# Linear-attention block on eight cores: the bounds of the weights are taken over partitions by a TensorE transpose, and 17 row groups are split while the others load

## Chip, cores and metric

One Trainium2 chip. The program runs on all 8 cores, each on one image of the batch of 8, with nothing shared between them. The metric is the device time of the slowest core in microseconds (us).

## The reference

The input x is 8 x 256 x 128 x 128 (batch, channels, rows, columns), f32. For each image, in short:

```python
xn = _gn(x)                                # group norm, 32 groups of 8 channels
xs = tokens(xn)                            # [n = 16384, c = 256]
q, k = proj(xs + pos, Wq, bq), proj(xs + pos, Wk, bk)
v = proj(xs, Wv, bv)                       # 8 heads of 32 channels
k, v = layer_norm(k) * gK + bK, layer_norm(v) * gV + bV      # over the 32 of a head
scores = einsum('bhnd,bhne->bhde', k, v) / n
out = einsum('bhnd,bhde->bhne', q, scores)
out = layer_norm(2 * out) * g_ln + b_ln    # over the 256 channels
x = x + from_tokens(out)
```

`pos` is a sine embedding: 128 channels that depend on the row, 128 on the column.

## The kernel before, in words

**The image and its groups.** The 16 MB image of a core stays in SBUF: 128 partitions, two halves of the channels (c = 0, 1), 32 groups of 4 rows (512 pixels). A group and half that is normalised is split into two f16 parts, `hi` (the rounded value) and `lo` (the rest), which overwrite the group's f32 values; three f16 matmuls then make a product of f32 quality.

**Opening.** SyncE loads weights and constants, then the image in 32 loads of 2 groups (line 345), the first channels' 16 first; a load waits for the landing of the one 8 before it. VectorE takes statistics of every group with `half_stats` (line 401), 64 tiles of 128x512. In between it does three other things. `bounds` (line 439) takes maxima of weights and gains along the free dimension. `inverse_bounds` (line 444) waits for GpSimd's `bounds_ready`. `group_mean` (407), `group_var` (413 to 418) and `group_scale` (424 to 430) close a half with a short exchange with TensorE (1033, 1037) and ScalarE (691); for c = 0 it ends with `rowshift`. The sums over the 8 channels of a group norm group are matmuls.

**Scales.** The f16 parts of the weights are scaled by a bound. GpSimd builds `lmat` and `lvt` (880 to 884), waits for the maxima, takes their maximum over the 128 partitions (`partition_all_reduce`, 886), works out the bound in steps of one to six columns (887 to 895), lets VectorE take reciprocals (444), and ends with `scales_ready` (903). ScalarE then scales and splits the weights and fills tables (670 to 686); its queue must be through with them before it takes `group_std(0)` (691).

**Early groups.** Once `rowshift` is there (c = 0 is closed), the first EARLY = 12 groups of c = 0 are normalised and split while c = 1 still loads: ScalarE normalises (700, four instructions a group) and casts `hi` (714), GpSimd subtracts for `lo` (`early_low`, 923). Every fourth of the 12 groups is normalised by VectorE (`early_normalise`, 458), which stands between two loads' statistics at the places of DVE_EARLY_AT. The normalised group lies in one of U0R = 4 buffers, so group g waits for `lo` of group g - 4. TensorE projects the first three pairs' c = 0 part (1043 to 1045). `keep_clock` (1028) issues matmuls whose results nobody reads: 6 from tile 61 of the statistics on, 3 and 7 more around the second `group_mean`.

**Phase 1.** 32 groups of two pairs of tiles (a pair is 2 x 128 pixels). The work of each engine is an order written out by hand in `phase1_group`. For each pair TensorE projects k and v (12 matmuls) and, four pairs later, adds up the scores (1075, in f16 parts 1066). VectorE evacuates (483), sums squares (512), takes reciprocals (517) and, once a group, splits k (`low_k`, 499). ScalarE squares (754), takes roots (779), normalises and casts c = 1 (721, 743), and normalises LATE = 3 tiles a group of the c = 0 groups that weren't done early (700); when a group is complete it casts it (714) and VectorE subtracts for `lo` (`late_low`, 473). GpSimd scales (937, 943, 949), and subtracts (927, 956). A kv buffer comes free for pair p when the scores of pair p - 4 are added; TensorE may be three pairs ahead of VectorE's evacuation.

**Mix and phase 2.** The scores become one 256 x 256 matrix (562 to 573). Phase 2 reads `hi` and `lo` again, projects, takes the layer norm, transposes back and adds x. The change leaves both alone.

**The order of a late group:**

```python
def late_tiles(g):
    tiles = [(EARLY + k // GTILES, k % GTILES) for k in range(LATE * g, LATE * (g + 1))]
    return [(n, t) for n, t in tiles if n < GROUPS]
# VectorE, in phase1_group(g), between sum_squares(p - 1) and inverse_std(p - 1):
if late_group(g - 1) is not None:
    late_low(late_group(g - 1))
```

## Time and profile before

| | |
|---|---|
| time, median of 3 runs (lowest to highest) | 445.48 us (445.08 to 446.26) |
| span of the profiled execution, slowest core (core 6) | 443.4 us |
| spans of the 8 cores | 437.8 to 443.4 us |
| busy: TensorE, VectorE, ScalarE, GpSimd | 80%, 84%, 73%, 68% |
| opening, until the first evacuation of phase 1 | 0 to 86 us |
| phase 1 and mix, until the first output tile | 86 to 322 us |
| phase 2 | 322 to 443 us |

The span runs from the first to the last instruction of the slowest core. The profiled execution has no time of its own beside it: what is measured around the span is the difference to the median, 2.1 us. "Busy" is a share of the span and averages over stages that have different limits, so the stages are read one at a time. PE is TensorE, DVE VectorE, ACT ScalarE, POOL GpSimd, SP SyncE. In a timeline a line may merge several like instructions (x8); the number in brackets is the idle time of that engine just before, with what ended it. "issue" there means that the trace shows nothing that the engine waited for.

### The profile page before, as it was taken

How to read it: one execution, taken by the hardware profiler on the slowest of the kernel's cores; microseconds unless marked ns; L12 is line 12 of the kernel's file. 1: busy time of each engine (PE TensorE's matmuls, PEld its weight loads, DVE VectorE, ACT ScalarE, POOL GpSimd, SP SyncE). 2: the span in 40 equal slices, each digit the busy share in tenths (PEclk: the TensorE clock that was granted, in tenths of full speed). 3: DMA queues.
4: the chain of work that ended last, by engine and by line, in shares of the span. 5: the costliest groups of instructions: out<-in, count | busy, mean ns of one | idle time of the engine just before them, and what ended most of it. 6: DMA issues, size and time to landing. Idle time of an engine off the chain costs nothing.

```text
span 443.4 us, 6998 instructions; the slowest of 8 cores (437.8 to 443.4 us)
## 1 busy us (share of the span) xinstructions
PE 353.5 (80%) x2420; PEld 241.9 (55%) x2420; DVE 374.6 (84%) x740; ACT 322.6 (73%) x639; POOL 303.1 (68%) x240
## 2 busy tenths in 40 slices
PE   3400233998898998989999989899799999999982
PEld 3400111454454554545454545455689999999971
DVE  0802999689999999999999999999488888888885
ACT  1001589398898888898889888674249999999993
POOL 2302436468998989999989899997206776666665
PEclk9855558799999999999999999999999999999997
DMA  7999970032221212121212222233256999999955
GB/s 216 303 317 321 334 256 1 1 92 68 71 79 60 92 48 91 48 92 49 91 47 94 63 77 73 66 88 99 95 143 217 302 292 302 306 300 314 292 196 189
DMA packets 39443, 68.58 MB, mean 155 GB/s; under 512 B 2128, under 2 KB 18512, under 8 KB 39408
## 3 DMA queue, kind: packets, MB, share of 16 engines
q1 hardware_dynamic: 39360, 68.01, 48.4%
q8 instruction: 19, 0.31, 0.3%
q14 instruction: 16, 0.13, 0.1%
q0 software_dynamic: 48, 0.13, 0.1%
HBM read 51.23 MB, written 16.90 MB: 154 GB/s over the span
## 4 chain that ended last, share of the span: by engine, by line
DVE 45%; ACT 24%; issue 15%; PE 11%; DMA 2%; POOL 1%; SPq 0%; DVEq 0%; ACTq 0%; POOLq 0%
DVE kv L483 13%; ACT sq L827 9%; ACT kv L837 9%; DVE ssum L512 9%; DVE kv L499 8%; DVE stats L401 4%; DVE rstd L517 3%; ACT u L700 3%; DMA x_image<-x_dram 2%; DVE x_image L473 2%; PE ps L1075 2%; PE ps L1045 2%; PE ps L1043 2%; PE ps L1044 2%; ACT ostd L824 2%
## 5 line engine op out<-in xcount | busy, mean ns | idle before, releaser
L1043 PE MATMUL ps<-wkv_hi,x_image 128*128 128x496 f16 x256 | 96.2, 376 | 6.2 <-POOL x_image L923 6.2
L1045 PE MATMUL ps<-wkv_hi,x_image 128*128 128x496 f16 x256 | 96.1, 375 | 0.0
L1044 PE MATMUL ps<-wkv_lo,x_image 128*128 128x496 f16 x256 | 96.1, 375 | 0.0
L965 POOL TENSOR_TENSOR x_image<-x_image,kv 128x1024 f32<-128x1024 f32 (+1 forms) x27 | 62.9, 2330 | 27.9 <-ACT kv L837 21.2
L949 POOL TENSOR_TENSOR kv<-kv,rstd 128x992 f32<-128x992 f32 (+1 forms) x35 | 76.3, 2181 | 6.7 <-DVE rstd L517 6.7
L483 DVE TENSOR_TENSOR kv<-ps,kvtab 128x992 f32<-128x992 f32 x63 | 72.6, 1153 | 3.7 <-PE ps L1075 2.2
L512 DVE TENSOR_REDUCE ssum<-sq 128x32 f32<-128x992 f32 x63 | 73.8, 1172 | 0.0
L937 POOL TENSOR_TENSOR sq<-kv,rstd 128x496 f32<-128x496 f32 x58 | 58.0, 1022 | 19.6 <-DVE rstd L517 19.6
L1104 PE MATMUL ps<-m_hi,x_image 128*128 128x256 f16 x256 | 69.8, 273 | 0.2 <-DVE m_lo L573 0.2
L1106 PE MATMUL ps<-m_hi,x_image 128*128 128x256 f16 x256 | 69.8, 273 | 0.0
L1105 PE MATMUL ps<-m_lo,x_image 128*128 128x256 f16 x256 | 69.8, 273 | 0.0
L754 ACT ACTIVATE sq<-kv 128x992 f32<-128x992 f32 x63 | 61.2, 1014 | 2.0 <-DVE kv L483 2.0
L827 ACT ACTIVATE sq<-sq,orstd 128x256 f32<-128x256 f32 x126 | 53.8, 497 | 7.8 <-DVE orstd L602 7.8
L700 ACT ACTIVATE u<-x_image,rowshift,grstd 128x128 f32<-128x128 f32 x116 | 48.3, 482 | 0.9 <-DVE rowshift L430 0.9
L401 DVE BATCH_NORM_STATS2 stats<-x_image 128x6 f32<-128x512 f32 x64 | 39.0, 677 | 11.3 <-DMA x_image<-x_dram 11.3
L594 DVE BATCH_NORM_STATS2 obn<-sq 128x6 f32<-128x256 f32 x128 | 44.6, 411 | 0.0
L837 ACT ACTIVATE kv<-ps,cst 128x512 f32<-128x512 f32 x62 | 44.2, 761 | 0.0
L589 DVE TENSOR_TENSOR sq<-ps,otab 128x512 f32<-128x512 f32 x64 | 41.3, 681 | 1.9 <-PE ps L1106 1.9
L1045 PEld LDWEIGHTS ps<-wkv_hi,x_image 128*128 128x128 f16 x256 | 25.2, 98 | 29.0 <-issue 1.0
L1043 PEld LDWEIGHTS ps<-wkv_hi,x_image 128*128 128x128 f16 x256 | 25.3, 99 | 28.6 <-issue 7.1
L1075 PEld LDWEIGHTS ps<-kv 128*128 128x128 f32 x280 | 36.4, 191 | 7.2 <-POOL kv L949 2.5
L1075 PE MATMUL ps<-kv 128*128 128x128 f32 x280 | 37.3, 276 | 2.2 <-POOL kv L949 1.6
(135 smaller groups left out, 626.4 us busy)
## 6 DMA issues: line engine op xcount, KB each, us to landing
x_image<-x_dram SPq DMA_DIRECT2D x60, 512.0 KB, 10.8
kvtab<-vrow_dram SPq DMA_DIRECT2D x32, 496.0 KB, 4.1
y_dram<-x_image SPq DMA_DIRECT2D x27, 512.0 KB, 4.9
kvtab<-x_dram SPq DMA_DIRECT2D x4, 512.0 KB, 4.2
y_dram<-kvtab SPq DMA_DIRECT2D x4, 512.0 KB, 4.8
kv<-wkv_dram SPq DMA_DIRECT2D x1, 512.0 KB, 5.7
y_dram<-x_image SPq DMA_DIRECT2D x2, 256.0 KB, 2.1
cst<-kept_dram SPq DMA_DIRECT2D x1, 489.5 KB, 7.5
```

Of the source, the lines that this page charges most:

```text
L483: dve.tensor_tensor(kept_places(kv[q][:]), heads(kv_ps[p % KVPS]), heads(kvtab[g % 2][:, 2 * h:2 * h + 2, 0:KV]), ALU.add).then_inc(kv_eva ...
L512: dve.tensor_reduce(ssum[:, p % KVR, :], squares(p)[:].rearrange("p (h d) -> p h d", d=DK)[:, :, 0:NR], AX.X, ALU.add).then_inc(summed, 1)
L827: ins = act.activation(z[i][:, t, :], z[i][:, t, :], ACT.Copy, scale=orstd[:, i, t:t + 1])
L837: ins = act.activation(wout[i][:, c, :], t_ps[i][:, c, :], ACT.Identity, bias=cols[:, 4, c:c + 1], scale=cols[:, 3, c:c + 1])
L949: pool.tensor_tensor(places, places, r.unsqueeze(len(places.shape) - 1).broadcast_to(list(places.shape)), ALU.mult).then_inc(scaled, 1)
L1043: pe.matmul(out, hi(c, g)[:, px], wkv_hi[:, c, :], start=c == 0, stop=False)
L1044: pe.matmul(out, hi(c, g)[:, px], wkv_lo[:, c, :], start=False, stop=False)
L1045: return pe.matmul(out, lo(c, g)[:, px], wkv_hi[:, c, :], start=False, stop=c == CH - 1)
L1075: mm = pe.matmul(s_ps[j], kv[q][:, t, C + j * P:C + (j + 1) * P], kv[q][:, t, j * P:(j + 1) * P], start=False, stop=False, skip_group_chec ...
L1104: pe.matmul(out, hi(c, g)[:, px], m_hi[:, c, :], start=c == 0, stop=False)
L1105: pe.matmul(out, hi(c, g)[:, px], m_lo[:, c, :], start=False, stop=False)
L1106: mm = pe.matmul(out, lo(c, g)[:, px], m_hi[:, c, :], start=False, stop=c == CH - 1)
```

## The change

- The maximum over partitions is no longer taken by GpSimd. TensorE transposes the 128x6 maxima into PSUM (6x128); VectorE takes the maximum along the free dimension (6x1) and multiplies a 6x6 identity by it; TensorE multiplies by ones (6x128), which puts the six maxima on all partitions; VectorE clamps them into the place that GpSimd wrote. VectorE's two pieces stand behind the statistics of load 2 and of load 3; TensorE's stand ahead of the two groups of `lmat` matmuls. `inverse_bounds` stands behind load 7, not behind load 5.
- EARLY is 17, not 12; odd groups of them (8) are normalised by VectorE, at eight places between statistics. LATE is 2, not 3, tiles a phase 1 group.
- ScalarE's first instruction is a Sqrt of one column, behind a wait for the memset of eps.

```diff
@@ -59,10 +59,9 @@
 LGROUPS = 2
 LOADS = CH * GROUPS // LGROUPS
 LQ = 8
-EARLY = 12
-LATE = 3
-DVE_EARLY = 4
-DVE_EARLY_AT = (2, 9, 13)
+EARLY = 17
+LATE = 2
+DVE_EARLY_AT = (2, 4, 5, 7, 9, 10, 12, 14)
 U0R = 4
 U1R = 3
 SPLITS = (PAIRS - 6) // 2
@@ -137,7 +136,8 @@
         eps = sb("eps", [P, 3])
         small = sb("small", [P, 32])
         maxes = sb("maxes", [P, 6])
-        max_all = sb("max_all", [P, 6])
+        max_one = sb("max_one", [6, 1])
+        max_diag = sb("max_diag", [6, 6])
         zero16 = sb("zero16", [P, P], F16)
         mmean = sb("mmean", [P, 4])
         spacer = sb("spacer", [P, 1])
@@ -155,6 +155,7 @@
         lone_gv = sq[0][:, 256:512].rearrange("p (j d) -> p j d", j=CH)
         kvpos = u1[0][:, 0:KV]
         qcol = sq[2][:, 0:CH * W].rearrange("p (j w) -> p j w", j=CH)
+        ones = sq[2][0:6, 256:256 + P]
         vrow = sq[0][:, 512:512 + KN]


@@ -190,6 +191,8 @@
         gn_ps = ps[:, 4, 0:2 * CH]
         turned_ps = ps[:, 0:2, 0:KV]
         bias_ps = ps[:, 7, 0:KV]
+        maxes_t = ps[0:6, 3, 0:P]
+        spread_ps = ps[:, 3, P:P + 6]
         lv_ps = ps[:, 4, 0:CH * (P + 1)].rearrange("p (j d) -> p j d", j=CH)

         def heads(a):
@@ -258,6 +261,11 @@
         ql_ready = sem("ql_ready")
         qcol_ready = sem("qcol_ready")
         bounds_ready = sem("bounds_ready")
+        eps_set = sem("eps_set")
+        maxes_turned = sem("maxes_turned")
+        max_found = sem("max_found")
+        max_spread = sem("max_spread")
+        max_ready = sem("max_ready")
         wkv_ready = sem("wkv_ready")
         vrow_ready = sem("vrow_ready")
         lmat_ready = sem("lmat_ready")
@@ -439,6 +447,16 @@
                     ins = dve.tensor_reduce(maxes[:, i:i + 1], src, AX.XY, ALU.max, apply_absolute_value=True)
                 ins.then_inc(setup_dve, 1)

+            def over_partitions():
+                dve.wait_ge(maxes_turned, 1)
+                dve.tensor_reduce(max_one[:], maxes_t, AX.X, ALU.max).then_inc(max_found, 1)
+                dve.wait_ge(max_found, 1)
+                dve.tensor_scalar(max_diag[:], ident[0:6, 0:6], max_one[:], None, ALU.mult).then_inc(max_found, 1)
+
+            def keep_bounds():
+                dve.wait_ge(max_spread, 1)
+                dve.tensor_scalar(small[:, 8:14], spread_ps, 1e-12, None, ALU.max).then_inc(max_ready, 1)
+
             def inverse_bounds():
                 dve.wait_ge(bounds_ready, 1)
                 dve.reciprocal(small[:, 20:22], small[:, 18:20]).then_inc(setup_dve, 1)
@@ -626,9 +644,13 @@

             half_stats(0, range(0, 2))
             bounds()
-            half_stats(0, range(2, 6))
+            half_stats(0, range(2, 3))
+            over_partitions()
+            half_stats(0, range(3, 4))
+            keep_bounds()
+            half_stats(0, range(4, 8))
             inverse_bounds()
-            half_stats(0, range(6, GROUPS // LGROUPS))
+            half_stats(0, range(8, GROUPS // LGROUPS))
             group_mean(0)
             half_stats(1, range(0, 1))
             group_var(0)
@@ -637,7 +659,7 @@
             for i in range(2, GROUPS // LGROUPS):
                 half_stats(1, range(i, i + 1))
                 if i in DVE_EARLY_AT:
-                    early_normalise(DVE_EARLY * (DVE_EARLY_AT.index(i) + 1) - 1)
+                    early_normalise(2 * DVE_EARLY_AT.index(i) + 1)
             group_mean(1)
             group_var(1)
             group_scale(1)
@@ -661,6 +683,8 @@
         @block.scalar
         def _(act):

+            act.wait_ge(eps_set, 1)
+            act.activation(gstd[:, 0:1], eps[:, 0:1], ACT.Sqrt)
             act.wait_ge(setup_pe, 1)
             for j in range(CH):
                 ins = act.activation(qcol[:, j, :], ps[:, 2, C + j * P:C + (j + 1) * P], ACT.Identity, bias=cols[:, 2, j:j + 1])
@@ -703,14 +727,14 @@
                         ins.then_inc(u0_act, 1)

             def on_dve(g):
-                return g < EARLY and g % DVE_EARLY == DVE_EARLY - 1
+                return g < EARLY and g % 2 == 1

             def high_first(g):

                 if on_dve(g):
-                    act.wait_ge(u0_dve, g // DVE_EARLY + 1)
+                    act.wait_ge(u0_dve, g // 2 + 1)
                 else:
-                    act.wait_ge(u0_act, g + 1 - min(g, EARLY) // DVE_EARLY)
+                    act.wait_ge(u0_act, g + 1 - min(g, EARLY) // 2)
                 act.copy(hi(0, g), u0[g % U0R][:]).then_inc(hi0_ready, 1)

             def normalise_second(g):
@@ -871,7 +895,8 @@
                 pool.wait_ge(setup_pool, step[0])

             pool.memset(zero16[:], 0.0)
-            pool.memset(eps[:, 0:1], EPS)
+            pool.memset(eps[:, 0:1], EPS).then_inc(eps_set, 1)
+            pool.memset(ones, 1.0).then_inc(eps_set, 1)
             pool.wait_ge(kept_loaded, 16)
             pool.wait_ge(setup_loaded, 16)

@@ -882,9 +907,7 @@
             link(ins)
             pool.tensor_tensor(lmat, lmat, lone_g, ALU.add)
             pool.tensor_tensor(lvt, lvt, lone_gv, ALU.add).then_inc(lmat_ready, 1)
-            pool.wait_ge(setup_dve, 1)
-            link(pool.partition_all_reduce(max_all[:], maxes[:], P, bass.bass_isa.ReduceOp.max))
-            link(pool.tensor_scalar(small[:, 8:14], max_all[:], 1e-12, None, ALU.max))
+            pool.wait_ge(max_ready, 1)

             r = float(DK) ** 0.5
             link(pool.tensor_scalar(small[:, 16:17], small[:, 10:11], r, small[:, 11:12], ALU.mult, ALU.add))
@@ -1008,6 +1031,11 @@
             for j in range(CH):
                 mm = pe.matmul(ps[:, 2, C + j * P:C + (j + 1) * P], wqt[:, j * P:(j + 1) * P], pos, start=True, stop=True)
             mm.then_inc(setup_pe, 1)
+            pe.wait_ge(setup_dve, 1)
+            pe.transpose(maxes_t, maxes[:], ident).then_inc(maxes_turned, 1)
+            pe.wait_ge(eps_set, 2)
+            pe.wait_ge(max_found, 2)
+            pe.matmul(spread_ps, ones, max_diag[:], start=True, stop=True).then_inc(max_spread, 1)

             pe.wait_ge(lmat_ready, 1)
             pe.wait_ge(qcol_ready, 1)
```

## Rows read from the trace of the kernel before

**Rows 1.** The page of the slowest core: its head, and TensorE's granted clock in 40 slices

```profile
span 443.4 us, 6998 instructions; the slowest of 8 cores (437.8 to 443.4 us)
...
PEclk9855558799999999999999999999999999999997
```

**Rows 2.** The longest waits of the first 86 us: engine, line, releaser, total, times, longest

```profile
DVE small L444 <- POOL small L895: 20.6, 1, 20.6
```

**Rows 3.** Timeline of the opening: start us, us, engine, line, work, idle before

```profile
15.68 4.98 DVE L401 BATCH_NORM_STATS2 stats<-x_image 128x6 f32<-128x512 f32 x8
...
24.39 0.40 POOL L886 PARTITION_ALL_REDUCE max_all<-maxes  x1 [8.92 <-issue]
39.21 0.26 POOL L887 TENSOR_SCALAR small<-max_all 128x6 f32<-128x6 f32 x1 [14.42 <-issue]
...
41.22 0.17 DVE L444 RECIPROCAL small<-small 128x2 f32<-128x2 f32 x1 [20.56 <-POOL small L895]
...
42.95 1.09 ACT L670 ACTIVATE kv<-ps,small 128x992 f32<-128x992 f32 x1 [29.42 <-POOL eps L903]
...
50.97 1.28 ACT L691 ACT_TABLE_LOAD   x1
...
53.29 1.02 DVE L407 BATCH_NORM_AGGREGATE mv<-stats 128x2 f32<-128x192 f32 x1
...
57.44 0.28 DVE L430 TENSOR_SCALAR rowshift<-cst,gshift 128x128 f32<-128x128 f32 x1
...
59.49 8.40 DVE L401 BATCH_NORM_STATS2 stats<-x_image 128x6 f32<-128x512 f32 x14
...
77.23 1.02 DVE L407 BATCH_NORM_AGGREGATE mv<-stats 128x2 f32<-128x192 f32 x1
```

**Rows 4.** SyncE's load issues: one of them, then all 32, then the last one's landing

```profile
37.35 0.33 SPq L345 DMA_DIRECT2D x_image<-x_dram  x1
...
L345 SPq DMA_DIRECT2D x_image<-x_dram x32: 327/328/977, 2.1 to 50.2; - x32
...
DMA to landing us min/median/max: 12.9/12.9/12.9
```

**Rows 5.** Timeline of the early groups: VectorE's, ScalarE's and GpSimd's pieces of one group

```profile
58.84 0.73 DVE L458 SCALAR_TENSOR_TENSOR u<-x_image,grstd,rowshift 128x512 f32<-128x512 f32 x1
...
63.94 1.64 ACT L700 ACTIVATE u<-x_image,rowshift,grstd 128x128 f32<-128x128 f32 x4
...
65.49 0.60 ACT L714 CAST x_image<-u 128x512 f16<-128x512 f32 x1
...
66.17 1.16 POOL L923 TENSOR_TENSOR x_image<-u,x_image 128x512 f16<-128x512 f32 x1 [0.31 <-ACT x_image L714]
```

**Rows 6.** Phase 1, timeline of VectorE: starts of phase groups, and one late_low (L473)

```profile
102.29 1.17 DVE L483 TENSOR_TENSOR kv<-ps,kvtab 128x992 f32<-128x992 f32 x1
...
145.95 1.18 DVE L483 TENSOR_TENSOR kv<-ps,kvtab 128x992 f32<-128x992 f32 x1
...
152.97 1.19 DVE L483 TENSOR_TENSOR kv<-ps,kvtab 128x992 f32<-128x992 f32 x1 [0.24 <-PE ps L1075]
...
156.48 1.25 DVE L473 TENSOR_TENSOR x_image<-u,x_image 128x512 f16<-128x512 f32 x1
...
160.04 1.18 DVE L483 TENSOR_TENSOR kv<-ps,kvtab 128x992 f32<-128x992 f32 x1
...
303.40 1.19 DVE L483 TENSOR_TENSOR kv<-ps,kvtab 128x992 f32<-128x992 f32 x1 [0.25 <-PE ps L1075]
```

**Rows 7.** All cores and the second statistics end of core 7 (first and last start)

```profile
core 7: 437.8 us, clock 0.940
...
L407 DVE BATCH_NORM_AGGREGATE mv<-stats x2: 1017/1017/1017, 48.4 to 72.4; 128x2 f32<-128x192 f32 x2
```

**Rows 8.** TensorE: seven dummy matmuls of the opening, and busy times of eight phase groups

```profile
80.88 3.05 PE L1028 MATMUL ps<-wkv_hi 128*128 128x496 f16 x7
...
144.00:202.00 58.00, 52.48 (x323) 29.60 (x322) 56.74 (x63) 50.55 (x96) 52.26 (x41) 1.00 0.23 71
```

## Prediction

> **What bounds the kernel now.** I read the page first, then the longest waits of the opening, then its timeline, SyncE's issues, VectorE's timeline in phase 1, and last the cores beside each other. The page's head gives a span of 443.4 us for the slowest core [rows 1]. The median of the runs is 445.48, so what lies around the span is about 2.1 us, and I add the same after.
>
> In the opening VectorE must take statistics of 64 tiles of the image before the second channels' mean exists. Its longest wait there is not for data but for GpSimd's scale chain: 20.6 us at the reciprocal of line 444 [rows 2]. The timeline shows why. The maxima are ready when VectorE goes back to statistics at 15.68. GpSimd's reduction over partitions is recorded at 24.39 for 0.40 us, but its next instruction starts only at 39.21; the gap is put down to "issue", so no other engine holds it. From 15.7 to 39.2, 23.5 us pass for six numbers, and line 444 runs at 41.22 [rows 3]. In that time loads go on landing: SyncE issues load n once load n-8 has landed, so its issue at 37.35 (the 24th) says that load 15, the last of the first channels, had landed. The last load is issued at 50.2 and lands 12.9 later, at 63.1 [rows 4]. VectorE has by then a backlog: it starts the first aggregate at 53.29 and the second at 77.23, 14 us after the last byte [rows 3]. So the opening is held by the reduction, then by VectorE, not by the loads.
>
> The cores confirm it. Core 7 starts its second aggregate at 72.4 and has a span of 437.8, so 365.4 us follow [rows 7]; on the slowest core 443.4 - 77.23 = 366.2 follow [rows 1, 3]. The cores differ by when the opening ends, hardly by what comes behind it. A microsecond taken off the opening is a microsecond off the span.
>
> In phase 1 VectorE is busy for 56.74 of 58.0 us, TensorE for 52.48, GpSimd for 52.26 [rows 8]. VectorE is the bound, so each late_low (line 473, 1.25 us [rows 6]) taken off it should show.
>
> **The change, part by part.**
>
> The new reduction: a transpose, a VectorE maximum of 6x128, a 6x6 product, a matmul with ones, a VectorE maximum of 128x6. The trace has none of them. The nearest rows are small: line 444 takes 0.17, the first tensor_scalar after the reduction 0.26 [rows 3]. I take 0.2 for each on VectorE and 0.5 for each on TensorE. They interleave with statistics that are 0.60 a tile (14 in 8.40 [rows 3]). Maxima at 15.7; load 2's two tiles until 16.9; maximum and product until 17.3; load 3's tiles until 18.5; keep_bounds until 18.7. GpSimd's chain then takes the 2.0 us that lie between 39.21 and 41.22, so bounds_ready comes at 20.7. Line 444 now stands behind loads 4 to 7, which VectorE finishes at about 24.5 (two tiles behind each landing, one load in some 1.7 us). The second half of GpSimd's chain, 41.22 to 42.95, ends at 26.3, against 42.95 before. TensorE is in order, so the two lmat groups wait behind the spreading matmul and end about 2 us later, at 21; ScalarE wants them only after 28. From the scales to the end of ScalarE's setup work 42.95 to 50.97 passed, 8.0 us [rows 3], so it is done at 34.3. It is first needed for the group's deviation at about 42. The slack of over 7 us is the cover for my unknown prices: had the new path cost nothing or 7 us more, the end would not move. The upper bound is the 23.5 of the reduction that it replaces, and that is a rival below.
>
> The Sqrt ahead of everything on ScalarE: 0.3 us and a table load moved to the start, beside loads that nobody has yet. The table load at 50.97 (1.28 [rows 3]) goes; ScalarE waited behind it anyway. Cost and gain nothing. The two memsets on GpSimd lie before 9 us, where it waits for a load: nothing.
>
> First aggregate: load 15 lands at 37.35, its two tiles end at 38.6. From the aggregate at 53.29 to rowshift's end at 57.72 it took 4.4 us with two loads' tiles in between [rows 3]. So rowshift is ready at 43.1, not 57.7: 14.6 earlier.
>
> Second aggregate: behind rowshift come 14 loads' 28 tiles at 0.60, 16.8 us, and now eight early normalisations instead of three, at 0.65 apart (58.84 to 59.49 [rows 3, 5]), 5.2 us. VectorE is through at 43.1 + 22.0 = 65.1. The loads alone would allow 63.1 + 1.2 = 64.3, so both limits nearly meet, and VectorE's is the later one. The five added normalisations cost 3.3 us there, of which the loads would take back all but 0.8.
>
> Does the loop around the four u0 buffers hold it up? VectorE's group g waits for GpSimd's lo of g-4. ScalarE needs 1.55 for one group's normalisation and 0.51 for a cast [rows 5]; two groups are one normalisation and two casts, 2.6 us. Starting at 43.1 it casts group 1 by 47.3, group 15 by 65.5 and group 16 by 66.0. GpSimd is 1.16 behind each cast [rows 5]. VectorE's group 5 comes up at 49.2 and lo(1) is there at 48.5; group 15 comes up at 63.3, lo(11) at 61.5. The smallest margin is 0.7, so no stall. ScalarE's next duty, the second deviation, comes 3.8 behind the second aggregate, at 69: free. GpSimd's last early lo ends near 67.2, before low_second of about 71.5.
>
> The vrow store leaves earlier, and SyncE's first two table loads go out directly behind the last image load, on the same queue. They can't be ahead of it. I take nothing; were they to share its bandwidth, 1 MB more would be 3 us.
>
> So the second aggregate starts at 65.1 and not at 77.23: **12.1 us**. The stretch from there to phase 1 is unchanged.
>
> Phase 1: late_low is done 15 times, not 20, in every second group instead of three of four. A group without one behind a group with one took 145.95 to 152.97, 7.02; one with, behind one without, 152.97 to 160.04, 7.07 [rows 6]. That is the whole new pattern. Groups 3 to 30 took 303.40 - 102.29 = 201.1 before [rows 6]; 14 such pairs take 14 x 14.09 = 197.3. Gain **3.8**. ScalarE has two late tiles a group, not three; in group 0, where VectorE waits for it, this gives one tile, 1.55/4 = **0.4**. In return the margin at the end is gone: group 31's late_low now stands in group 30. It ends 4.76 behind that group's start (156.48 + 1.25 - 152.97 [rows 6]). Only then may TensorE project pair 62: 12 matmuls at half of the 3.05/7 that seven take at the lower clock, 2.6, and the scores behind them, which VectorE's buffer waits for; 52.48 busy for 16 pairs is 3.3 a pair [rows 8], with the scores. 4.8 + 3.3 + 0.1 = 8.2 against the 7.0 at which VectorE would be there: a new wait of **1.2**. Phase 1 gives 3.0 net. Its bounds are nothing and 5 x 1.25 = 6.3, if every removed late_low counted in full.
>
> Sum on the profiled core: 443.4 - 12.1 - 3.0 = 428.3. The slowest core will be another, since now the landings and not the reduction set the order; behind the second aggregate the two cores differed by 0.8, which I add: 429.1. With 2.1 around it, **431.2 us**.
>
> **The rivals.**
>
> Phase 1 gives nothing. GpSimd is busy for 52.26 of 58 and TensorE for 52.48 [rows 8]; if their loop sets the pace of the lighter groups, the three go: 434.2. Against it: the two transitions that I sum are measured, waits included. Chance 0.12.
>
> The clock comes back late. TensorE idles from its early projections (over by about 53 now) until tile 61 of the statistics, near 62.7, longer than before. The row of granted clocks shows it low in slices 3 to 6 and half back in the next ones [rows 1], and the dummies at 80.88 still ran 0.4 apart [rows 8]. If the clock rises some 3 us later against the work than before, a dozen projections run at 0.42 instead of 0.21: 2.5 more, 433.7. Chance 0.10.
>
> The hold stays. If what takes 23.5 us isn't the reduction but something that GpSimd's queue meets there in any case, the scales come at 42.95 as before. Then rowshift is at 57.7, the second aggregate at 57.7 + 22.0 = 79.7, 2.5 later than now, and phase 1 gives back 3.0: 445.0. For it: the reduction's own record is 0.40, the rest "issue" [rows 3]. Against it: no other GpSimd instruction in these rows has such a gap. Chance 0.05. The Trainium skill, GPSIMD Engine Reference, section "When to use GPSIMD", names GpSimd as the engine for reductions over the partition dimension and counts them among what only it can do; by that rule taking this one away gains nothing in the opening and the time would be this rival's. The trace disagrees as far as it goes: 23.5 us for 128x6 is worse than any detour whose parts I could name.
>
> Slower than before: TensorE stays at the lower clock when phase 1 begins. There its 52.48 busy in 58 [rows 8] would be 105: 13.1 us a group in place of 7.05, 6.1 lost with each. The gain of 14.3 is gone after 2.3 groups, and the kernel measurably slower from 2.6. The low spell in the opening lasts four slices, 44 us [rows 1]; one as long here is 3.4 groups, 20 us, and 451. For it: more idle time ahead of the dummies. Against it: the same 16 dummies raised the clock before, and phase 1 itself is denser work. Chance 0.03.
>
> **How the numbers follow.** The forecast has 0.70; its own range is 429.5 to 433, from the bounds of phase 1 and the landing of the last load (a microsecond between cores). The rivals have 0.12, 0.10, 0.05 and 0.03. From 428.5 to 435.0 all but the last two and some tails are held. Below the forecast lie a full 6.3 in phase 1 (427.9); above it two of the misses together (436.7). About 0.3%, 1.3 us, can be told from no change. Faster: the first three cases, 0.92, and a little of the fourth: 0.93. Same: most of the fourth, 0.04. Slower: 0.03.
>
> **What would show it.** Line 444 near 24.6 without a wait of 20 us; rowshift near 43; the second aggregate at 65 on most cores, with VectorE never idle for long between; no partition reduction on GpSimd; in phase 1 groups of 7.0 and 7.1 in turn, 15 late_lows, and one wait of about a microsecond at the evacuation of pair 62. I am wrong if the second aggregate comes after 67 (waits at line 458, or later landings), if phase 1 is no shorter, or if projections stand 0.4 apart in phase 1.

## The result and the profile after

The changed kernel takes 0.9727 of the time of the one before, 95% interval 0.9697 to 0.9756: from 446.1 us (the median of the runs beside it) to about 433.5 (433.03 and 434.01 in the two runs that the ratio rests on; 433.65 at the median when it was run again beside an experiment). The forecast was 431.2, so it is faster as forecast, and 2.3 us are missing. 433.5 lies within the 428.5 to 435.0 that the forecast and its nearest rivals were to cover together, but 0.5 above the forecast's own range of 429.5 to 433. In the execution whose trace stands here four of the eight cores ran at a lower TensorE clock that doesn't come from the kernel; I read core 6, which did not, as did cores 0, 1 and 7.

The cores' spans and clocks, of the changed kernel:

```profile
core 1: 430.9 us, clock 0.935
...
core 6: 431.6 us, clock 0.935
```

Against core 6 of before, 443.4 us, that is 11.8 less. The opening, core 6, changed kernel (start us, us, engine, line, work):

```profile
16.20 0.27 PE L1035 MATMUL ps<-cst,maxes 128*6 128x128 f32 x1 [4.63 <-DVE maxes L447]
17.25 0.26 DVE L452 TENSOR_REDUCE max_one<-ps 6x1 f32<-6x128 f32 x1
17.55 0.22 DVE L454 TENSOR_SCALAR max_diag<-cst,max_one 6x6 f32<-6x6 f32 x1
...
17.91 0.56 PE L1038 MATMUL ps<-max_diag,sq 6*128 6x6 f32 x2 [1.44 <-DVE max_diag L454]
...
18.88 0.13 DVE L458 TENSOR_SCALAR small<-ps 128x6 f32<-128x6 f32 x1
...
24.34 0.15 DVE L462 RECIPROCAL small<-small 128x2 f32<-128x2 f32 x1
...
26.05 1.09 ACT L694 ACTIVATE kv<-ps,small 128x992 f32<-128x992 f32 x1 [13.82 <-POOL eps L926]
...
37.98 1.02 DVE L415 BATCH_NORM_AGGREGATE mv<-stats 128x2 f32<-128x192 f32 x1
...
41.34 0.26 ACT L715 ACTIVATE gstd<-ps,eps 128x1 f32<-128x1 f32 x1 [7.29 <-PE ps L1065]
...
42.15 0.29 DVE L438 TENSOR_SCALAR rowshift<-cst,gshift 128x128 f32<-128x128 f32 x1
...
46.58 0.73 DVE L476 SCALAR_TENSOR_TENSOR u<-x_image,grstd,rowshift 128x512 f32<-128x512 f32 x1
...
48.42 1.56 DVE L476 SCALAR_TENSOR_TENSOR u<-x_image,grstd,rowshift 128x512 f32<-128x512 f32 x1
```

The six maxima leave VectorE at 16.1; the transpose is at 16.20, VectorE's two pieces at 17.25 and 17.55, the spreading matmuls at 17.91, and the bounds are in place at 18.88 + 0.13. What took 23.5 us takes 2.9: the five pieces are 1.4 of it, and 1.2 is spent behind two loads' statistics (0.8 ahead of the maximum, 0.4 ahead of the clamp). The reciprocal is at 24.34 (41.22 in [rows 3]), the scales are used at 26.05 (42.95), the first aggregate starts at 37.98 (53.29), rowshift ends at 42.44 (57.72). Up to here the forecast was 24.5, 26.3, 38.6 and 43.1.

Then comes what I had not costed. The early normalisation at line 476 takes 0.73 at 46.58 and 1.56 at 48.42. The second half of the first channels' groups, same view, and GpSimd's instruction at that time in a narrower window of it:

```profile
62.09 1.15 POOL L946 TENSOR_TENSOR x_image<-u,x_image 128x512 f16<-128x512 f32 x1
62.30 1.48 DVE L476 SCALAR_TENSOR_TENSOR u<-x_image,grstd,rowshift 128x512 f32<-128x512 f32 x1
```

GpSimd subtracts from 62.09 to 63.24; VectorE's instruction is on record from 62.30 to 63.78, 0.54 past GpSimd's end, of the 0.73 that the whole instruction takes undisturbed. So it did most of its work only when GpSimd was through. Grouped, eight of them (columns: busy us in all, mean ns of one):

```profile
L476 DVE SCALAR_TENSOR_TENSOR u<-x_image,grstd,rowshift 128x512 f32<-128x512 f32 x8 | 10.0, 1254 | 0.0
```

10.0 us, where three took 2.2 before and eight at 0.73 would be 5.8. The second aggregate and the first evacuation of phase 1:

```profile
68.57 1.02 DVE L415 BATCH_NORM_AGGREGATE mv<-stats 128x2 f32<-128x192 f32 x1
...
76.71 2.29 DVE L501 TENSOR_TENSOR kv<-ps,kvtab 128x992 f32<-128x992 f32 x2 [1.65 <-PE ps L1073]
...
92.75 1.18 DVE L501 TENSOR_TENSOR kv<-ps,kvtab 128x992 f32<-128x992 f32 x1
...
99.77 1.19 DVE L501 TENSOR_TENSOR kv<-ps,kvtab 128x992 f32<-128x992 f32 x1 [0.24 <-PE ps L1103]
```

The aggregate starts at 68.57, against 77.23 in [rows 3] and a forecast of 65.1. On the eight cores it starts at 67.1 to 68.9, and at 66.9 to 68.2 in a later execution of the same kernel. The prediction had named a start after 67 as a sign of being wrong. The first evacuation follows at 76.71, and from 92.75 to 99.77 one of phase 1's lighter groups takes 7.02. The end of phase 1:

```profile
283.02 1.19 DVE L501 TENSOR_TENSOR kv<-ps,kvtab 128x992 f32<-128x992 f32 x1 [0.24 <-PE ps L1103]
...
291.54 1.19 DVE L501 TENSOR_TENSOR kv<-ps,kvtab 128x992 f32<-128x992 f32 x1 [1.37 <-PE ps L1103]
```

VectorE waits 1.37 us for TensorE in front of the evacuation of pair 62, the new wait of the forecast, and this group takes 8.5 us, not 7.1.

In sum, core 6 of both kernels:

| stretch | before | after | difference | forecast |
|---|---|---|---|---|
| start to second aggregate | 77.23 | 68.57 | -8.7 | -12.1 |
| to the first evacuation of phase 1 | 8.6 | 8.1 | -0.5 | 0 |
| phase 1, first evacuation to that of pair 62 | 217.5 | 214.8 | -2.7 | -3.0 |
| the rest | 140.0 | 140.1 | 0 | 0 |
| span | 443.4 | 431.6 | -11.8 | -15.1 |

So 3.3 us are missing on this core, and only 2.3 in the time. The forecast had added 0.8 for another core becoming the slowest, and 2.1 for what lies around the span; in the two runs the slowest span is 431.3 and 432.2, and the time is 1.7 and 1.8 above it. Together these two terms were 1.0 us too generous and hid part of the miss, by luck.

### The profile page after: what moved, and what is told of

Its sections match the earlier page's. It is cut to its first block, busy times and chain, and to the rows that moved or that the text cites. A ratio compares the mean times of both kernels' runs of the same rounds, so it can differ in the third digit from the quotient of the medians.

```text
span 453.2 us, 6992 instructions; the slowest of 8 cores (430.9 to 453.2 us)
## 1 busy us (share of the span) xinstructions
PE 379.0 (84%) x2423; PEld 258.6 (57%) x2423; DVE 379.6 (84%) x743; ACT 318.6 (70%) x619; POOL 309.0 (68%) x244
## 4 chain that ended last, share of the span: by engine, by line
PE 46%; DVE 38%; DMA 7%; issue 5%; SPq 1%; ACT 1%; POOL 1%; DVEq 0%; ACTq 0%; POOLq 0%
DVE kv L501 11%; DVE kv L517 8%; PE ps L1132 7%; PE ps L1134 7%; PE ps L1133 7%; PE ps L1150 7%; DMA x_image<-x_dram 7%; DVE ssum L530 6%; DVE stats L409 4%; PE ps L1103 3%; PE ps L1071 3%; PE ps L1073 3%; PE ps L1072 3%; DVE rstd L535 3%; DVE u L476 2%
## 5 line engine op out<-in xcount | busy, mean ns | idle before, releaser
L1132 PE MATMUL ps<-m_hi,x_image 128*128 128x256 f16 x256 | 78.2, 306 | 0.0
L1133 PE MATMUL ps<-m_lo,x_image 128*128 128x256 f16 x256 | 78.2, 306 | 0.0
L1134 PE MATMUL ps<-m_hi,x_image 128*128 128x256 f16 x256 | 78.2, 306 | 0.0
L960 POOL TENSOR_TENSOR sq<-kv,rstd 128x496 f32<-128x496 f32 x58 | 58.0, 1022 | 16.1 <-DVE rstd L535 16.1
L607 DVE TENSOR_TENSOR sq<-ps,otab 128x512 f32<-128x512 f32 x64 | 44.2, 691 | 18.4 <-PE ps L1150 13.2
L409 DVE BATCH_NORM_STATS2 stats<-x_image 128x6 f32<-128x512 f32 x64 | 40.3, 678 | 15.2 <-DMA x_image<-x_dram 15.2
L1150 PE MATMUL ps<-cst,sq 128*128 128x128 f32 x256 | 39.9, 309 | 2.6 <-ACT sq L851 2.6
L724 ACT ACTIVATE u<-x_image,rowshift,grstd 128x128 f32<-128x128 f32 x96 | 41.1, 483 | 0.9 <-DVE rowshift L438 0.9
```

Of the source, the lines that this page charges most:

```text
L1132: pe.matmul(out, hi(c, g)[:, px], m_hi[:, c, :], start=c == 0, stop=False)
L1133: pe.matmul(out, hi(c, g)[:, px], m_lo[:, c, :], start=False, stop=False)
L1134: mm = pe.matmul(out, lo(c, g)[:, px], m_hi[:, c, :], start=False, stop=c == CH - 1)
L1150: mm = pe.transpose(t_ps[i][:, c, t * W:(t + 1) * W], z[i][:, t, c * P:(c + 1) * P], ident)
```

## Experiments

Theory: the reduction over partitions held the opening; with it gone the opening is bound by VectorE, whose early normalisation reads two tensors from SBUF and cannot run beside an instruction of GpSimd. The rivals were that the hold belongs to something else in GpSimd's queue, and that the longer pieces come from the loads, from a hidden wait, or from any work beside GpSimd.

**The old reduction in the changed kernel.**

```diff
-            pool.wait_ge(max_ready, 1)
+            pool.wait_ge(setup_dve, 1)
+            link(pool.partition_all_reduce(max_all[:], maxes[:], P, bass.bass_isa.ReduceOp.max))
+            link(pool.tensor_scalar(small[:, 8:14], max_all[:], 1e-12, None, ALU.max))
```

and without the pieces on TensorE and VectorE.

> The changed kernel with GpSimd's own reduction over partitions put back; early groups, late tiles and the Sqrt at the start stay. Theory (the reduction held the opening, and VectorE's eight early normalisations are each lengthened from 0.73 to about 1.45 us while GpSimd subtracts beside them): line 444's reciprocal is back at 36 to 41 us, rowshift at 57.7 on the slowest core, the second aggregate 26.2 later at 83.9, phase 1 2.7 shorter: about 449.5 us, ratio 1.008 to the kernel before. Rival A (the hold isn't the reduction's own): the reciprocal comes near 24 here too, time as the changed kernel, 433.5. Rival B (the lengthening belongs to the image loads that still land, not to GpSimd): with the loads over by 63, the pieces after 63 are 0.73 again, second aggregate about 80 to 81, 446.

Measured: 447.56 us, ratio 1.0033 (1.0009 to 1.0056). The reciprocal is back at 36.6 to 41.2, so rival A is out: the hold is the reduction's. The kernel is slightly slower than before (0.3%), as the rest of the change then costs more in the opening than it gives in phase 1. Core 6, VectorE:

```profile
68.65 1.48 DVE L465 SCALAR_TENSOR_TENSOR u<-x_image,grstd,rowshift 128x512 f32<-128x512 f32 x1
...
74.87 1.48 DVE L465 SCALAR_TENSOR_TENSOR u<-x_image,grstd,rowshift 128x512 f32<-128x512 f32 x1
...
78.65 1.24 DVE L465 SCALAR_TENSOR_TENSOR u<-x_image,grstd,rowshift 128x512 f32<-128x512 f32 x1
...
81.13 1.02 DVE L414 BATCH_NORM_AGGREGATE mv<-stats 128x2 f32<-128x192 f32 x1
```

The pieces take 1.48 and 1.24 at the same places as in the changed kernel, at 68 to 80 us, when the last load had landed at 64.7: rival B is out too. My figure was 1.9 too high, in the main because the reciprocal stands behind load 7 here and not behind load 5: the first aggregate follows it by 9.7 us, not by 12.1.

**The new reduction alone.**

```diff
-EARLY = 17
-LATE = 2
-DVE_EARLY_AT = (2, 4, 5, 7, 9, 10, 12, 14)
+EARLY = 12
+LATE = 3
+DVE_EARLY = 4
+DVE_EARLY_AT = (2, 9, 13)
```

> The new reduction with the old early groups (12, three of them on VectorE) and LATE = 3. Theory: the reduction alone moves rowshift to 42.4; VectorE then needs 16.8 for 28 tiles and 2 to 4.5 for three normalisations, so it is waiting for loads at the end and the second aggregate starts at the floor of the last landing plus 1.3, 64.5 to 65.5; phase 1 as before. Span 443.4 - 12.3 - 0.5 = 430.6, time about 432.4, that is 1 us FASTER than the whole change (433.5): what 17 groups give in phase 1 (2.7) is less than what they cost in the opening (3.5). Rival: if the stretch behind the second aggregate is what the early groups shorten, this kernel is 2.7 slower than the change, 436.

Measured: 432.59 us (432.49 to 432.7), ratio 0.9712 (0.9684 to 0.974). The slowest core:

```profile
56.80 2.54 DVE L410 BATCH_NORM_STATS2 stats<-x_image 128x6 f32<-128x512 f32 x4 [0.68 <-DMA x_image<-x_dram]
59.84 1.29 DVE L410 BATCH_NORM_STATS2 stats<-x_image 128x6 f32<-128x512 f32 x2 [0.49 <-DMA x_image<-x_dram]
61.04 1.70 DVE L477 SCALAR_TENSOR_TENSOR u<-x_image,grstd,rowshift 128x512 f32<-128x512 f32 x1
...
65.17 1.02 DVE L416 BATCH_NORM_AGGREGATE mv<-stats 128x2 f32<-128x192 f32 x1
```

VectorE waits for loads at 56.80 and 59.84 and starts the second aggregate at 65.17 (63.2 to 65.2 on the eight cores). The last load of this core was issued at 49.9 and landed 12.7 later, at 62.6; with 1.3 for its statistics the landings alone would allow 63.9. So here too the lengthened early normalisation (1.70 at 61.04) costs about a microsecond. But it is one (on six of the eight cores none), where the change has six on every core. This one part (with the Sqrt at ScalarE's start, which stays in) gives all of the gain. To compare it with the whole change, both ran once more on one chip.

> The changed kernel once more, beside the one with the new reduction alone on the same chip. Spans of the profiled cores 430.2 to 432.2 as before, 433.4 us. With VectorE held up by GpSimd in its early normalisations, it should be slower than the reduction alone by 0.5 to 1.5 us.

> The new reduction with 12 early groups and LATE = 3, on the same chip as the changed kernel: 432.6 us, 0.5 to 1.5 below it. Rival: the two are the same within 0.3, and what the 17 groups cost in the opening they give back in phase 1.

Measured: the change 433.65 us (433.37 to 433.89), ratio 0.9729 (0.97 to 0.9759); the reduction alone 432.75 (432.1 to 433.15), ratio 0.971 (0.968 to 0.974). The intervals overlap, as both carry the scatter of the kernel before, but the times of the two don't: the 17 groups cost 0.9 us net in this form.

**Row shifts in PSUM.** The second tensor of VectorE's early normalisation comes from PSUM.

```diff
+        rows_ps = ps[:, 4, 384:384 + P // 2 + 16]
...
+                    dve.tensor_scalar(rows_ps, pos[:, 0:P // 2 + 16], gshift[:, i], None, ALU.add).then_inc(rows_copied, 1)
...
-                dve.wait_ge(gn_dve, 8)
-                rows = rowshift[:, g * GTILES:(g + 1) * GTILES]
+                dve.wait_ge(rows_copied, 1)
+                rows = rows_ps[:, g * GTILES:(g + 1) * GTILES]
```

> The changed kernel, but VectorE's early normalisation reads its second tensor (the row shifts) from a copy in PSUM, so only one of its inputs is in SBUF. Theory (contention of a VectorE instruction that reads two tensors from SBUF with a GpSimd instruction at the same time): each piece takes 0.7 to 0.8 us instead of 1.24 to 1.56 beside GpSimd's subtraction, second aggregate at 64.9 to 65.3 instead of 68.6, time about 430.0. Rival A (GpSimd beside it lengthens any VectorE instruction of this size): pieces stay near 1.4, time 433.5. Rival B (the record holds a hidden wait for a buffer): pieces stay near 1.4 as well, or idle time appears in front of them.

Measured: 430.65 us (430.06 to 431.37), ratio 0.967 (0.9643 to 0.9696). VectorE's groups of the opening, slowest core:

```profile
L479 DVE SCALAR_TENSOR_TENSOR u<-x_image,grstd,ps 128x512 f32<-128x512 f32 x8 | 5.8, 730 | 0.0
```

Eight in 5.8 us, 730 ns each, with GpSimd's subtractions beside them as before. Both rivals are out: in this form it is the second read from SBUF. With the rows in PSUM the 17 groups do pay, as this kernel is 1.9 us below the reduction alone in the same session (432.59). The reduction alone with its three pieces reading from PSUM was not run, so how much of these 1.9 the groups give is open. The same core's timeline shows what is late next:

```profile
62.68 1.29 DVE L411 BATCH_NORM_STATS2 stats<-x_image 128x6 f32<-128x512 f32 x2 [1.26 <-DMA x_image<-x_dram]
...
65.85 1.02 DVE L417 BATCH_NORM_AGGREGATE mv<-stats 128x2 f32<-128x192 f32 x1
```

VectorE waits 1.26 for a load: the landings are the bound again, up to the last piece that stands behind it.

**Row by row.** Four instructions of 128 columns with two scalars per partition, one tensor only.

```diff
-                dve.scalar_tensor_tensor(u0[g % U0R][:].rearrange("p (r w) -> p r w", w=W), ...
+                for t in range(GTILES):
+                    row, px = g * GTILES + t, slice(t * W, (t + 1) * W)
+                    ins = dve.tensor_scalar(u0[g % U0R][:, px], xr[:, 0, g, px], grstd[:, 0:1], rowshift[:, row:row + 1],
+                                            ALU.mult, ALU.add)
+                ins.then_inc(u0_dve, 1)
```

> The changed kernel, but VectorE normalises an early group in four instructions of 128 columns with the row shift as a per-partition scalar, so there is no second tensor. Theory (two SBUF inputs are the cause): no lengthening, four pieces at about 0.2 each, 0.8 to 0.9 a group, second aggregate at 65.3 to 66, time about 430.7. Rival A (any VectorE instruction is lengthened beside GpSimd): about 1.4 a group, time 433.5. If this faster one-tensor form locks GpSimd out instead, GpSimd's subtractions go from 1.15 to 1.3 or more, without cost for the end.

Measured: 439.12 us, ratio 0.9857 (0.9828 to 0.9886), 5.5 above the change's 433.65. My theory as it stood ("two SBUF inputs") is too narrow. Slowest core; first a group with GpSimd idle, then one beside it:

```profile
43.56 1.10 DVE L477 TENSOR_SCALAR u<-x_image,grstd,rowshift 128x128 f32<-128x128 f32 x4
...
46.96 2.82 DVE L477 TENSOR_SCALAR u<-x_image,grstd,rowshift 128x128 f32<-128x128 f32 x4
```

and the two pairs that overlap, each in the timeline of a narrow window:

```profile
46.92 1.15 POOL L946 TENSOR_TENSOR x_image<-u,x_image 128x512 f16<-128x512 f32 x1 [0.90 <-ACT x_image L738]
...
46.96 1.20 DVE L477 TENSOR_SCALAR u<-x_image,grstd,rowshift 128x128 f32<-128x128 f32 x1
...
48.03 1.15 POOL L946 TENSOR_TENSOR x_image<-u,x_image 128x512 f16<-128x512 f32 x1
...
48.08 1.19 DVE L477 TENSOR_SCALAR u<-x_image,grstd,rowshift 128x128 f32<-128x128 f32 x1
```

Undisturbed, four take 1.10, so the price of 0.8 to 0.9 that I had expected was too low as well. Beside GpSimd the first of 128 columns takes 1.20, to 48.16; GpSimd began 0.04 earlier and ends at 48.07. The second, at 48.08, is caught by the next subtraction (48.03) and takes 1.19; the last two, with GpSimd idle, take 0.59 together. A group cut into four can be caught more than once: 2.82. GpSimd lost nothing (two in 2.27, as with the rows in PSUM). So this one-tensor form is shut out as well.

The Trainium skill, page SBUF — State Buffer, section "Who interferes with whom", has the rule: VectorE and GpSimd share one pair of ports; a VectorE instruction with two SBUF inputs (beside a GpSimd instruction that reads SBUF), or a copy or tensor_scalar in a two-port mode, contends for it, and whoever holds it keeps it for a whole instruction. The traces agree in each of the three forms: 1.24 to 1.56 with two SBUF inputs, 1.20 for 128 columns of tensor_scalar, 0.73 with the second input in PSUM. That the tensor_scalar ran in a two-port mode I infer from the page, no row says it.

**The hold taken apart.** The reduction of before issued twice:

```diff
+            link(pool.partition_all_reduce(max_again[:], maxes[:], P, bass.bass_isa.ReduceOp.max))
-            link(pool.partition_all_reduce(max_all[:], maxes[:], P, bass.bass_isa.ReduceOp.max))
+            link(pool.partition_all_reduce(max_all[:], max_again[:], P, bass.bass_isa.ReduceOp.max))
```

> The kernel before with GpSimd's reduction over partitions issued twice in a row, the second over the first one's result; nothing else. It splits the 23.5 us. Theory A (8.6 us of it, ahead of the record, are paid at the first use only, 14.8 are each reduction's own): the reciprocal of line 444 comes 14.8 later than the 36 to 41 of before, at 51 to 56, and with VectorE's backlog all behind it moves alike, about 460.5 us. Theory B (each use pays all): 23.5 later, about 469. Rival (one-off start-up of GpSimd is nearly all, the reduction itself is short as its 0.40 us record says): the reciprocal moves by under 2 us, 446 to 448.

Measured, in one run: 447.61 us, within the 443.78 to 447.71 of the kernel before beside it; the reciprocal is at 36.5 to 42.9 on the eight cores. GpSimd on the slowest core:

```profile
25.82 0.40 POOL L887 PARTITION_ALL_REDUCE max_again<-maxes  x1 [10.08 <-issue]
26.31 0.37 POOL L888 PARTITION_ALL_REDUCE max_all<-max_again  x1
40.84 0.26 POOL L889 TENSOR_SCALAR small<-max_all 128x6 f32<-128x6 f32 x1 [14.16 <-issue]
```

The second reduction follows the first by 0.49 us and the gaps on both sides are like those of [rows 3] (8.92 and 14.42): theories A and B are wrong, the reduction itself is short. I then took the 23 us for a start-up and started one early:

```diff
             pool.memset(eps[:, 0:1], EPS)
+            link(pool.memset(warm[:], 0.0))
+            link(pool.partition_all_reduce(warm_all[:], warm[:], P, bass.bass_isa.ReduceOp.max))
```

> The kernel before with one more reduction over partitions, of a zeroed tile, as GpSimd's third instruction of work, at about 1 us; the real one stays where it was. Issued twice in a row it cost no more than once, so some 22 of the 23.5 us are a start-up. Theory A (paid once in an execution, at the first use): GpSimd is held until about 24, then does its 5.7 us of preparation, and the real reduction takes 0.5 to 1: reciprocal of line 444 near 33 on the slowest cores instead of 41, everything behind it 6 to 8 earlier, about 439 us. Theory B (paid at each change from GpSimd's ordinary instructions to this one): held twice, reciprocal at 54 to 56, about 460 us. Theory C (the start-up runs beside GpSimd's other work, or is shorter where the image isn't loading): reciprocal at 24 to 30, 432 to 436 us.

Measured: 461.82 us (460.25 to 462.37), ratio 1.0332 (1.0271 to 1.0393). Slowest core, GpSimd:

```profile
13.08 0.40 POOL L878 PARTITION_ALL_REDUCE warm_all<-warm  x1 [12.05 <-issue]
24.34 0.61 POOL L884 TENSOR_SCALAR sq<-kvtab,cst 128x128 f32<-128x128 f32 x1 [10.87 <-issue]
...
29.80 0.72 POOL L888 TENSOR_TENSOR sq<-sq 128x256 f32<-128x256 f32 x1
43.50 0.40 POOL L890 PARTITION_ALL_REDUCE max_all<-maxes  x1 [12.99 <-issue]
56.29 0.26 POOL L891 TENSOR_SCALAR small<-max_all 128x6 f32<-128x6 f32 x1 [12.39 <-issue]
```

Theory B: it is paid each time that GpSimd goes over from its ordinary instructions to this one (12.1 from 1.0 to 13.08, and 13.0 ahead of 43.50) and again when it goes back (10.9 and 12.4). The reciprocal comes at 51.4 to 58.3. In what form it is paid, these rows don't show; the record says "issue".

**Fewer groups on VectorE.** Every fourth of the 17, with VectorE's places at loads 3, 6, 10 and 13 (`DVE_EARLY_AT`); `DVE_EARLY` is 4:

```diff
-                return g < EARLY and g % 2 == 1
+                return g < EARLY and g % DVE_EARLY == DVE_EARLY - 1
```

> The changed kernel, but only every fourth of the 17 early groups (four, not eight) is normalised by VectorE, ScalarE takes thirteen. Theory (ScalarE's chain then bounds): 13 x 1.55 + 17 x 0.51 = 28.8 behind rowshift's 42.4, so ScalarE is free at 71.3 or later; the second aggregate starts with the loads at about 65 and its deviation (2.8 behind) waits 3.3 for ScalarE; the first evacuation is at 76.5 as in the changed kernel, 433.5 us. Rival (ScalarE's casts overlap better than they add): 431.5.

Measured: 434.68 us (433.3 to 435.3), ratio 0.9752 (0.97 to 0.9805). Slowest core:

```profile
65.12 0.75 DVE L477 SCALAR_TENSOR_TENSOR u<-x_image,grstd,rowshift 128x512 f32<-128x512 f32 x1 [2.40 <-POOL x_image L947]
...
68.30 1.02 DVE L416 BATCH_NORM_AGGREGATE mv<-stats 128x2 f32<-128x192 f32 x1
```

Against the change the times can't be told apart (0.9697 to 0.9756). The second aggregate isn't back at 65: it is at 67.3 to 68.9 on the eight cores, as late as in the change. ScalarE does bound, but not where I had put it, and the forecast of 433.5 came near by another way: VectorE's own piece waits 2.40 us for a buffer (GpSimd's lo, behind ScalarE's casts), the statistics stand behind it, and the second aggregate moves to 68.30. ScalarE ends its last early casts at 71.1 and takes the deviation at 71.48, so there it is just in time.

**Better versions.** With the rows in PSUM, first VectorE's last piece behind load 13 instead of 14:

```diff
-DVE_EARLY_AT = (2, 4, 5, 7, 9, 10, 12, 14)
+DVE_EARLY_AT = (2, 4, 5, 7, 9, 10, 12, 13)
```

> Row shifts in PSUM, and VectorE's last early normalisation behind load 13 of the second channels instead of load 14. Theory (VectorE now waits for loads: 1.3 us ahead of load 14 on one core): the piece falls into that wait, and the second aggregate comes 0.3 to 0.65 earlier than with the rows in PSUM alone, 63.2 to 65.2; 430.2 us. Rival (the piece waits there for GpSimd's lo of group 11, so nothing is won): 430.65 as with the rows in PSUM alone.

Measured: 430.09 us (429.79 to 430.19), ratio 0.9656 (0.9615 to 0.9696); second aggregate at 63.6 to 64.5 on the eight cores (63.5 to 65.8 without). The intervals of the two overlap, so the 0.6 us are shown by the trace and not by the times. Then 18 groups, with (2, 4, 5, 7, 9, 10, 12, 13, 14):

> Row shifts in PSUM and 18 early groups, nine on VectorE (at loads 2, 4, 5, 7, 9, 10, 12, 13, 14). Theory: one more VectorE piece and one more cast cost 0 to 0.65 in the opening; in phase 1 the last late_low comes in group 28, so TensorE's wait at pair 62 (1.4 us) goes, and one group has no late_low (0.35 to 0.7): 429.2 us, 1.4 under the rows in PSUM alone. Rival (the opening is full, VectorE's piece waits for GpSimd or ScalarE's casts come after the second aggregate's deviation): the opening grows by 1.5 or more, 430.7 or above.

Measured: 430.19 us (430.06 to 430.36), ratio 0.9659 (0.9619 to 0.97). The wait at pair 62 is gone, but the second aggregate starts at 64.5 to 65.8, where the kernel before this one has 63.6 to 64.5: given in one place, taken in the other. At last, three late tiles in each of the first four groups of phase 1, with 17 groups:

```diff
-            tiles = [(EARLY + k // GTILES, k % GTILES) for k in range(LATE * g, LATE * (g + 1))]
+            first, last = (LATE * n + min(n, LEAD) for n in (g, g + 1))
+            tiles = [(EARLY + k // GTILES, k % GTILES) for k in range(first, last)]
```

> Row shifts in PSUM, last VectorE piece behind load 13, and three late tiles instead of two in phase 1's first four groups, so that the last late_low comes in group 28 and not 30. Same number of late_lows. Theory: TensorE's wait at pair 62 (VectorE idle 1.4 us in front of that evacuation) goes and nothing else moves by over 0.3: 428.8 us, against 430.1 without. Rival (ScalarE's extra tile in groups 0 to 3 delays its roots, on which VectorE waits there): 429.8 to 430.3.

Measured: 429.45 us (428.3 to 430.32), ratio 0.9612 (0.9565 to 0.9659), the lowest median of all, but its interval overlaps those of the three before it. Slowest core, the evacuations of the last two whole groups:

```profile
280.30 1.19 DVE L506 TENSOR_TENSOR kv<-ps,kvtab 128x992 f32<-128x992 f32 x1 [0.24 <-PE ps L1108]
...
287.01 1.19 DVE L506 TENSOR_TENSOR kv<-ps,kvtab 128x992 f32<-128x992 f32 x1 [0.24 <-PE ps L1108]
```

In front of pair 62's evacuation VectorE is idle for 0.24, not 1.37, and the last group takes 6.7, not 8.5. Of these 1.8 us phase 1 keeps 0.8 (214.1 from its first evacuation to pair 62's, 214.9 without the lead): the rest is lost elsewhere, which my "nothing else moves by over 0.3" had excluded.

## Why the prediction was right, and where not

**The reduction as the hold: right.** The old one put back brings the hold back (the reciprocal at 36.6 to 41.2); the new one alone gives 432.6. The slack that I claimed was there: ScalarE waited 7.3 us in front of the deviation at 41.34. The rival that the hold stays is refuted. So is, for this case, the rule of the Trainium skill, GPSIMD Engine Reference, section "When to use GPSIMD", that GpSimd is the only option for a reduction over partitions: 2.9 us by TensorE and VectorE against 23.5 on GpSimd.

**The second aggregate at 65.1: wrong by 3.5**, and this is the term that failed. Its start, rowshift, was 0.7 earlier than forecast. The 22.0 behind it were 26.1: the eight early normalisations, which I costed at 0.65 apart from one row [rows 5], took 10.0 instead of 5.8 on record. 65.1 - 0.7 + 4.2 = 68.6 is what was measured. The price came from an instruction at 58.84 with GpSimd idle. Of the three early normalisations of before none started while GpSimd was at work, so no duration of theirs could show it. Yet the trace had two signs, both on core 6 of before. The first is what one of the three did to GpSimd:

```profile
67.81 0.73 DVE L458 SCALAR_TENSOR_TENSOR u<-x_image,grstd,rowshift 128x512 f32<-128x512 f32 x1
...
68.23 1.33 POOL L923 TENSOR_TENSOR x_image<-u,x_image 128x512 f16<-128x512 f32 x1 [0.90 <-ACT x_image L714]
```

GpSimd's subtraction starts 0.31 before VectorE is through and takes 1.33, not 1.16. (In the changed kernel the longest of them takes 1.61.) The second is a window of 0.7 us:

```profile
79.21 1.16 POOL L923 TENSOR_TENSOR x_image<-u,x_image 128x512 f16<-128x512 f32 x1
79.38 1.00 DVE L418 TENSOR_TENSOR gvar<-gsq,mv 128x1 f32<-128x1 f32 x1
```

A one-column instruction of VectorE with two SBUF inputs, 0.16 long at its other use, lasts 1.00, until GpSimd's subtraction ends at 80.37. I took that from the timeline as given and asked neither why nor what a second instruction of this kind would meet. In the changed kernel it is 0.16 again, as GpSimd is idle there; that covers the 0.5 gained between the aggregate and phase 1.

**The loop around the buffers: right as a limit** (no idle time in front of VectorE's pieces in the changed kernel), and it decides once ScalarE gets more groups: 2.40 at one piece.

**Phase 1: right.** 7.02 and 7.08 in turn, 15 late_lows, 2.7 of the forecast 3.0: 0.4 in the first three groups as forecast, 2.3 instead of 2.6 from group 3 to pair 62, where the wait is 1.37 and not 1.2. The lead of the last experiment has the same 15 late_lows without that wait.

**The clock: neither rival came, but it had a price.** TensorE was idle for 13.2 us ahead of its dummy matmuls (6.8 before), and its stretch from the second aggregate to the first evacuation was 8.1 us on this core, against 8.6. On the eight cores it is 7.4 to 8.9, against 7.8 to 9.1. How much of it is the lower clock shows beside the slowest core of the reduction alone; the seven dummy matmuls of the changed kernel, then those of the reduction alone:

```profile
71.57 3.05 PE L1056 MATMUL ps<-wkv_hi 128*128 128x496 f16 x7
```

```profile
68.08 1.62 PE L1057 MATMUL ps<-wkv_hi 128*128 128x496 f16 x7
```

The first seven ran at a granted clock of 0.50 (1.2 GHz), the second at 1.00 (2.4 GHz), and there the stretch was 7.3 us. On the other cores of the reduction alone it was up to 8.3. What decides on which core the clock comes back early is not shown.

**What the whole was made of.** The reduction alone would have been the better change, by 0.9 us. I had summed the two parts and never against one another: the five added normalisations stood in my sum at 0.8 net of the loads, with 3.0 from phase 1 against it. Core 6 of the changed kernel against the slowest core of the reduction alone: the second aggregate is 3.4 later (68.57 against 65.17), the stretch behind it 0.9 longer (8.14 against 7.27), phase 1 2.7 shorter (214.8 against 217.5), the rest 0.9 shorter (140.1 against 140.9). The spans differ by the sum of these, 0.7 (431.6 against 430.9).

## What to carry to other kernels

Before taking an instruction's price from one row, look at what the other engines did in that moment; for VectorE and GpSimd, sort the rows of one form by whether the other was at work. Here the gaps called "issue" before and after GpSimd's reduction belonged to going over to it and back: a second call right behind the first cost nearly nothing, an earlier call made it worse, and moving the work to other engines removed them. When a change has two parts, forecast each alone.

## What the runs showed of the hardware that was not expected

- VectorE and GpSimd shut each other out for whole instructions, in three sizes of VectorE's: one column took 1.00 instead of 0.16, 128 columns 1.20 where four undisturbed take 1.10 together, 512 columns mostly 1.24 to 1.56 (once 1.70) instead of 0.73. GpSimd's subtraction of 512 columns took up to 1.61 instead of 1.15. With VectorE's second tensor in PSUM neither loses: 0.73 and 1.16.
- GpSimd's reduction over partitions takes about half a microsecond when it follows another; going over to it cost 8 to 13 us and going back 10 to 15.6, at every change.
